# Shifted products of a convolution kernel without the columns and rows beyond an image

## The edit

In the second convolution the two side taps (`b` 0 and 2) read and write 2 x 208 columns instead of 2 x 224; the source has no zero columns any more and they are not cleared, and the middle tap comes first, as it opens the bank with all 448 columns. In the last stage a product whose shift leaves the image drops the 16 columns of each row, or the whole row, that lie beyond it; the first product into each bank keeps its full width and reads the zeros. Numbers of products and weight loads stay as they are. Of the 1,584 matmuls of the second convolution 1,056 get 416 columns. Of the 5,040 main matmuls of the last stage 2,128 keep 448 columns, 2,500 get 416, 140 get 224 and 272 get 208.

```diff
 def conv2(nc, w2, y, stats, mv, tmp, coef, pv):
...
-        v_hi = sb("b_v_hi", [P, 2, MT, v_cols], F32R)
-        v_lo = sb("b_v_lo", [P, 2, MT, v_cols], F32R)
+        v_whole = v_f[:, :, :, :].rearrange("p k b w -> p (k b w)")
+        v_hi = sb("b_v_hi", [P, 2, MT, 2 * ROW], F32R)
+        v_lo = sb("b_v_lo", [P, 2, MT, 2 * ROW], F32R)
...
-        def moving(v, g, k, col):
-            at = v[:, g % 2, k, col * NB:]
-            return bass.AP(at.tensor, at.offset, [at.ap[0], [ROW + NB, 2], [1, ROW]])
...
+        def product(to, w, v, b, **flags):
+
+            width = ROW - NB * abs(b - 1)
+            at, source = NB * max(1 - b, 0), NB * max(b - 1, 0)
+            return nc.tensor.matmul(as_rows(to)[:, :, at:at + width], w, as_rows(v)[:, :, source:source + width], **flags)
...
-            nc.gpsimd.memset(zero[:, :], 0.0).then_inc(pads_done, 1)
-            for v in (v_hi, v_lo):
-                for n in range(3):
-                    at = v[:, :, :, n * (ROW + NB):n * (ROW + NB) + NB]
-                    nc.gpsimd.memset(at.bitcast(F32), 0.0).then_inc(pads_done, 1)
-            pool.wait_ge(pads_done, 7)
+            nc.gpsimd.memset(zero[:, :], 0.0).then_inc(zero_done, 1)
+            pool.wait_ge(zero_done, 1)
...
-                nc.scalar.activation(padded(v_hi, g, 1), v_f[:, :, :, :], ACT.Copy).then_inc(hi_done, 1)
+                nc.scalar.activation(halves_of(v_hi, g), v_whole, ACT.Copy).then_inc(hi_done, 1)
...
-            pe.wait_ge(pads_done, 7)
...
-                    steps = [(w, v, k, b) for k in range(MT) for b in range(3)
+                    steps = [(w, v, k, b) for k in range(MT) for b in (1, 0, 2)
                              for w, v in ((w_hi, v_hi), (w_lo, v_hi), (w_hi, v_lo))]
                     for at, (w, v, k, b) in enumerate(steps):
-                        ins = nc.tensor.matmul(banks_of(g)[m][:, 0:COLS], w[:, k, of, b, m * P:(m + 1) * P],
-                                               moving(v, g, k, b), start=at == 0, stop=at == len(steps) - 1)
+                        ins = product(banks_of(g)[m][:, 0:COLS], w[:, k, of, b, m * P:(m + 1) * P], v[:, g % 2, k, :], b,
+                                      start=at == 0, stop=at == len(steps) - 1)
...
+def inside(ring, tile, r, shift, whole):
+
+    dr, dc = shift
+    if whole:
+        return two_rows(ring, tile, r + dr, NB + NB * dc), slice(0, 2), slice(0, ROW)
+    first, last = max(r + dr, 0), min(r + 1 + dr, H - 1)
+    width, to = ROW - NB * abs(dc), NB * max(-dc, 0)
+    a, b = row_at(tile, first), row_at(tile, last)
+    at = ring[:, a, NB + NB * max(dc, 0):]
+    rows = [[(b - a) * ROWP, 2]] if last > first else []
+    return bass.AP(at.tensor, at.offset, [at.ap[0], *rows, [1, width]]), slice(first - r - dr, last - r - dr + 1), \
+        slice(to, to + width)
...
+        def shifted_product(to, w, side, tile, r, shift, whole, **flags):
+            source, rows, cols = inside(side, tile, r, shift, whole)
+            return nc.tensor.matmul(place_in(to, rows, cols), w, source, **flags)
...
-                        ins = nc.tensor.matmul(hid(o, j), w[p % 2][rows, WPP + 2 * o + odd, :],
-                                               two_rows(side[rows], tile, r + dr, NB + NB * dc),
-                                               start=o == 0 and n == 0, stop=o == 1 and n == 2)
+                        first = o == 0 and n == 0
+                        ins = shifted_product(hid(o, j), w[p % 2][rows, WPP + 2 * o + odd, :], side[rows], tile, r,
+                                              shift, first, start=first, stop=o == 1 and n == 2)
...
-                    ins = nc.tensor.matmul(hid(o, j), w[p % 2][:, o * OCT + j, :],
-                                           two_rows(side, tile, r + dr, NB + NB * dc),
-                                           start=o == 1 and n == 0, stop=o == 0 and n == 2)
+                    first = o == 1 and n == 0
+                    ins = shifted_product(hid(o, j), w[p % 2][:, o * OCT + j, :], side, tile, r, shift, first,
+                                          start=first, stop=o == 0 and n == 2)
...
-                        ins = nc.tensor.matmul(hid(1, j), w[p % 2][half, OCT + j, :],
-                                               two_rows(side[half], tile, r + dr, NB + NB * dc),
-                                               start=first and n == 0, stop=False)
+                        ins = shifted_product(hid(1, j), w[p % 2][half, OCT + j, :], side[half], tile, r, shift,
+                                              first and n == 0, start=first and n == 0, stop=False)
```

More of the change, by code:

```diff
@@ L380, in conv2 @@
 def conv2(nc, w2, y, stats, mv, tmp, coef, pv):
-    v_cols = 2 * (ROW + NB) + NB
     with ExitStack() as c:
@@ L403, in conv2 @@
         w_in = [sem(f"b_w_in{k}") for k in range(MT)]
-        w_step, w_round, pads_done = sem("b_w_step"), sem("b_w_round"), sem("b_pads_done")
+        w_step, w_round, zero_done = sem("b_w_step"), sem("b_w_round"), sem("b_zero_done")
         bn_step, sqrt_in, sqrt_out, bn_done = sem("b_bn_step"), sem("b_sqrt_in"), sem("b_sqrt_out"), sem("b_bn_done")
@@ L438, in banks_of, with halves_of @@
             return bank[g % 4]
-        def padded(v, g, col):
-            at = v[:, g % 2, 0, col * NB:]
-            return bass.AP(at.tensor, at.offset, [at.ap[0], [v_cols, MT], [ROW + NB, 2], [1, ROW]])
-        def moving(v, g, k, col):
-            at = v[:, g % 2, k, col * NB:]
-            return bass.AP(at.tensor, at.offset, [at.ap[0], [ROW + NB, 2], [1, ROW]])
-        as_rows = lambda a: a.rearrange("p (b w) -> p b w", w=ROW)
+        as_rows = lambda a: a.rearrange("p (b w) -> p b w", w=ROW)
+        def halves_of(v, g):
+            return v[:, g % 2, :, :].rearrange("p k n -> p (k n)")
+        def product(to, w, v, b, **flags):
+            width = ROW - NB * abs(b - 1)
+            at, source = NB * max(1 - b, 0), NB * max(b - 1, 0)
+            return nc.tensor.matmul(as_rows(to)[:, :, at:at + width], w, as_rows(v)[:, :, source:source + width], **flags)
         @block.sync
@@ L567, in lo @@
                 dve.wait_ge(hi_done, g + 1)
-                nc.vector.tensor_tensor(padded(v_lo, g, 1), v_f[:, :, :, :], padded(v_hi, g, 1).bitcast(F32),
-                                        ALU.subtract).then_inc(lo_done, 1)
+                nc.vector.tensor_tensor(halves_of(v_lo, g), v_whole, halves_of(v_hi, g).bitcast(F32), ALU.subtract)\
+                    .then_inc(lo_done, 1)
             def transformed(g):
@@ L576, in transformed @@
                     dve.wait_ge(sums_done, sums_of(g))
-                    nc.vector.scalar_tensor_tensor(v_f[:, :, :, :].rearrange("p k b w -> p (k b w)"), sums[:, 0, :],
+                    nc.vector.scalar_tensor_tensor(v_whole, sums[:, 0, :],
                                                    FOUR[f][0], sums[:, 1, :], op0=ALU.mult, op1=ALU.add)\
@@ L1076, in acc, with place_in @@
             return banks[2 * o + half][:, 0:ROW]
+        def place_in(a, rows, cols):
+            at = as_rows(a)
+            return at[:, rows.start, cols] if rows.stop - rows.start == 1 else at[:, rows, cols]
+        def shifted_product(to, w, side, tile, r, shift, whole, **flags):
+            source, rows, cols = inside(side, tile, r, shift, whole)
+            return nc.tensor.matmul(place_in(to, rows, cols), w, source, **flags)
         def columns(half):
@@ L1358, in rest_products @@
                         j, tile = 2 * q + odd, o + (q + 1) % 2
-                        dr, dc = SHIFTS[shift_of(p * WPP + o * OCT + j, 2 * p + tile == KT)]
+                        shift = SHIFTS[shift_of(p * WPP + o * OCT + j, 2 * p + tile == KT)]
                         rows = slice(q * QUARTER, (q + 1) * QUARTER)
-                        ins = nc.tensor.matmul(hid(o, j), w[p % 2][rows, WPP + 2 * o + odd, :],
-                                               two_rows(side[rows], tile, r + dr, NB + NB * dc),
-                                               start=o == 0 and n == 0, stop=o == 1 and n == 2)
+                        first = o == 0 and n == 0
+                        ins = shifted_product(hid(o, j), w[p % 2][rows, WPP + 2 * o + odd, :], side[rows], tile, r,
+                                              shift, first, start=first, stop=o == 1 and n == 2)
                         if o == 1 and n == 2:
@@ L1369, in main_products @@
                 tile = o if j in (0, 1) else o + 1 if j in (6, 7) else WT + o
-                dr, dc = SHIFTS[shift_of(p * WPP + o * OCT + j, tile == 2 and p == PASSES - 1)]
+                shift = SHIFTS[shift_of(p * WPP + o * OCT + j, tile == 2 and p == PASSES - 1)]
                 for n, (w, side) in enumerate(((w_hi, v_hi), (w_lo, v_hi), (w_hi, v_lo))):
-                    ins = nc.tensor.matmul(hid(o, j), w[p % 2][:, o * OCT + j, :],
-                                           two_rows(side, tile, r + dr, NB + NB * dc),
```

(11 more changed lines are left out.)

## The program it belongs to

```python
# layer 0
out = relu(bn(conv(x, w1, b1, 1, 0)))        # 1x1, 1024 -> 256
out = relu(bn(conv(out, w2, b2, 1, 1)))      # 3x3, padded, 256 -> 256
out = bn(conv(out, w3, b3, 1, 0))            # 1x1, 256 -> 1024
x = relu(x + softplus(residual_scale) * out)
# layer 1: the image and its eight shifts, zeros beyond the border
per_g = perceive(x).reshape(b, 64, 9 * 16, 14, 14)
hdn = relu(einsum('bmchw,mdc->bmdhw', per_g, w1) + b1)     # 144 -> 128 for each model
dx = einsum('bmdhw,mcd->bmchw', hdn, w2) + b2              # 128 -> 16 for each model
x = x + dx
```

## The kernel as it stood

| what | value |
|---|---|
| time, median of 3 runs | 2765.66 us (2765.01 to 2774.81) |
| profiled execution, its own time | 2770.43 us |
| its span | 2768.7 us |
| granted TensorE clock, mean | 0.991 |
| TensorE busy (matmul; weight load) | 98%; 81% |
| VectorE, ScalarE, GpSimd busy | 73%, 53%, 24% |
| chain that ended last | TensorE 65%, of it main products 38%, output products 13%, quarter products 12%, half products 3% |

### Profiler output for the unedited kernel

The page is one execution under the profiler, slowest core; times in us unless marked ns, Lnnn a source line. Parts: engine busy times, 40 slices in busy tenths (PEclk is TensorE's granted clock), DMA queues, the critical chain, the costliest instruction groups (busy, mean ns, idle before and its releaser), DMA issues.

```text
span 2768.7 us, 56700 instructions
## 1 busy us (share of the span) xinstructions
PE 2703.1 (98%) x22528; PEld 2250.3 (81%) x22528; DVE 2022.7 (73%) x2976; ACT 1472.8 (53%) x2446; POOL 677.3 (24%) x589
## 2 busy tenths in 40 slices
PE   8999799997999799999999999999999999999999
PEld 8999699997999677887787778777877887777777
DVE  5555677666556788877778877777877787777775
ACT  4443422215666555656555655565555655555564
POOL 0000554530000322232222223222322232223221
PEclk9999999999999899999999999999999999999999
DMA  6554000003565655555555455555555555555552
GB/s 234 192 192 141 35 1 1 1 1 121 186 225 205 199 191 171 172 179 164 168 183 189 165 170 172 179 164 186 180 175 167 169 179 167 167 166 172 177 161 75
DMA packets 250485, 425.18 MB, mean 154 GB/s; under 512 B 17160, under 2 KB 247560, under 8 KB 250120
## 3 DMA queue, kind: packets, MB, share of 16 engines
q1 hardware_dynamic: 250248, 421.93, 45.9%
HBM read 319.09 MB, written 102.78 MB: 152 GB/s over the span
## 4 chain that ended last, share of the span: by engine, by line
PE 65%; DMA 1%; SPq 0%; DVE 0%; issue 0%; DVEq 0%
PE d_bank L1372 38%; PE d_bank L1444 13%; PE d_bank L1361 12%; PE d_bank L1385 3%; DMA coef_spill<-coef 0%; DMA y<-y_spill 0%; SPq L1164 0%; DVE y L1317 0%; SPq L1134 0%; DVE y L1272 0%; DVE d_y_res L1287 0%; SPq L1146 0%; DVE d_v L1279 0%; SPq L1115 0%; DVE d_res L1300 0%
## 5 line engine op out<-in xcount | busy, mean ns | idle before, releaser
L1372 PE MATMUL d_bank<-d_v,d_w_hi 128*128 128x448 f32 x3360 | 988.5, 370 | 2.5 <-ACT y L1238 1.7
L1238 ACT ACTIVATE y<-d_bank,par 128x448 f32<-128x448 f32 (+1 forms) x1008 | 559.3, 590 | 525.0 <-PE d_bank L1361 272.7
L1317 DVE TENSOR_SCALAR y<-d_bank,par 128x448 f32<-128x448 f32 x896 | 580.8, 680 | 349.4 <-PE d_bank L1372 212.5
L1201 POOL CAST d_v<-d_v 64x896 fp32r<-64x896 f32 x448 | 502.1, 1121 | 1296.7 <-ACT y L1222 1267.0
L1372 PEld LDWEIGHTS d_bank<-d_v,d_w_hi 128*128 128x128 f32 x3360 | 631.5, 188 | 91.6 <-issue 34.9
L1372 PE MATMUL d_bank<-d_v,d_w_lo 128*128 128x448 f32 x1680 | 616.0, 367 | 0.0
L1444 PE MATMUL d_bank<-y,d_w_out 128*32 128x224 f32 x7168 | 364.7, 355 | 2.9 <-DVE y L1317 0.4
L1361 PE MATMUL d_bank<-d_v,d_w_hi 32*128 32x448 f32 x3584 | 333.7, 401 | 16.1 <-DVE d_v L1279 16.1
L1372 PEld LDWEIGHTS d_bank<-d_v,d_w_lo 128*128 128x128 f32 x1680 | 315.9, 188 | 25.0
L1444 PEld LDWEIGHTS d_bank<-y,d_w_out 128*32 128x32 f32 x7168 | 210.6, 109 | 151.5 <-ACT y L1238 69.5
L1272 DVE SCALAR_TENSOR_TENSOR y<-y,coef 128x448 f32<-128x448 f32 x336 | 291.3, 894 | 9.3 <-DMA y<-y_spill 9.2
(11 more groups left out here) (123 smaller groups left out, 3269.1 us busy)
## 6 DMA issues: line engine op xcount, KB each, us to landing
y<-x_dram SPq DMA_DIRECT2D x84, 672.0 KB, 5.0
y<-y_spill SPq DMA_DIRECT2D x84, 672.0 KB, 6.4
y_spill<-c_y SPq DMA_DIRECT2D x28, 1792.0 KB, 6.3
d_x_res<-xr_dram SPq DMA_DIRECT2D x112, 448.0 KB, 6.1
out_dram<-d_res SPq DMA_DIRECT2D x224, 224.0 KB, 2.0
a_x<-x_dram SPq DMA_DIRECT2D x26, 1792.0 KB, 7.0
d_y_res<-y_spill SPq DMA_DIRECT2D x112, 112.0 KB
y<-x_dram SPq DMA_DIRECT2D x28, 448.0 KB, 3.7
```

The lines of the kernel that those rows point to most:

```text
L1201: nc.gpsimd.tensor_copy(two_rows_of_tiles(ring[half], WT, 2, r), two_rows_of_tiles(ring[half], tile, 2, r)).then_inc(mix_done, 1)
L1238: nc.scalar.activation(h[:, n % HB, cols], hid(pos // OCT, k % OCT)[:, cols], ACT.Relu, bias=pv("hid_b")[:, k:k + 1]).then_inc(h_act, 1)
L1317: nc.vector.tensor_scalar(h[:, n % HB, :], hid(pos // OCT, k % OCT), pv("hid_b")[:, k:k + 1], 0.0, ALU.add, ALU.max).then_inc(h_dve, 1)
L1372: ins = nc.tensor.matmul(hid(o, j), w[p % 2][:, o * OCT + j, :], two_rows(side, tile, r + dr, NB + NB * dc), start=o == 1 and n == 0, stop ...
```

## On the chip

Change in run time: -3.1%.

| | before | after |
|---|---|---|
| time, median | 2768.55 us (2765.01 to 2774.81, 4 runs) | 2681.02 us (2677.16 to 2689.11, 4 runs) |
| ratio | 1 | 0.9685, 95% interval 0.9654 to 0.9717 |
| span of the profiled execution | 2768.7 us | 2676.5 us |
| second convolution, first to last product | 330.2 us | 320.7 us |
| third convolution (unchanged) | 279.1 us | 274.4 us |

The changed kernel is 87.5 us faster by the medians, 92.2 us by the profiled spans. Of the spans' difference 78.9 us lie in the last stage, 9.5 us in the second convolution and 4.7 us in the third, whose code is the same. A stage's time runs from the start of the first to the start of the last product that writes its banks.

A forecast was written before the change was run, and what follows sets the result against it. TensorE, by the columns it streams, was taken as the bound; savings of 15, 36, 25 and 8 us sum to 84 us, less 10 us for waits on VectorE, giving 2,692 us, between 2,668 and 2,762 us.

The forecast's parts named there:

- Streaming or weight loads: Second convolution's pitch: 448 columns streaming, 203 ns, was taken as bound; if loads bound it, time stays 2,766 us.
- Main products of 416 columns: Last stage: 2,500 main products each lose 32 columns, 14.5 ns, saving 36 us.
- Short products: Last stage: 412 main products keeping 208 or 224 columns lose 33 to 100 ns each, 14 to 41 us, say 25.
- Waits of the short steps: Last stage: VectorE, busy 73% over the whole span, is waited for more often in short steps; 10 us taken back.
- Quarter products: Last stage: they run four at a time, the widest sets the time, and they give some 8 us.
- Second convolution: 1,056 products of the second convolution each lose 32 columns, 14.5 ns, saving 15 us.
- The other side: Last stage: products under half width stream worse, 0.37 us each, costing 120 us against 51 gained; about 2,835 us; slower 0.11.

## Looking back

### Why the prediction was right, and where terms missed

Forecast were 2,692 us, between 2,668 and 2,762 us; measured were 2,681 us. The main cause of the gain is that TensorE bounds both stages and its pitch, the time from the start of one product to the next, follows the columns that stream: of the 92.2 us between the profiled spans 78.9 us lie in the last stage and 9.5 us in the second convolution. The forecast had 59 us (36, 25 and 8, less 10 for waits) and 15 us for them. So the mechanism held, but its terms missed in both directions and in part cancel.

Summed from start to start, the last stage's main products take 69.8 us less than before, its quarter products (four side by side, 32 rows each) 8.6 us less and its half products (64 rows) 3.8 us less; its output products, which the change leaves alone, take 3.3 us more. Mean pitches of the low x high main products in the traces of the last stage, in us (384 columns from a kernel that leaves out 32 columns more):

```
columns          448     416     384     224     208
pitch          0.205   0.190   0.176   0.108   0.105
cols at 2.4G   0.187   0.173   0.160   0.093   0.087
difference     0.018   0.017   0.016   0.015   0.018
```

Each such product costs its columns at 2.4 GHz and some 15 to 18 ns more, so 32 columns are worth 14 to 15 ns, where the forecast had 14.5. The Trainium skill, "TensorE: Matmul & The Clock Gate", section "Back-to-back issue gap", has N / 2.4 plus 2.5 ns for the isolated gap of a warm array. In this case's stream, with a weight load for each product, the slope agrees; the addend does not, and the measurement decides. At the low clock (1.2 GHz; granted clock 0.50 from 315.4 to 316.4 us) products of 416 columns in the changed kernel's second convolution start 0.34 to 0.35 us apart. The Trainium skill has N / 1.2 for it in the same section, and 347 ns for 416 columns agrees with the trace.

```profile
315.39 0.55 PE L450 MATMUL b_m<-b_v_lo,b_w_hi 128*128 128x416 f32 x1
315.74 0.55 PE L450 MATMUL b_m<-b_v_hi,b_w_hi 128*128 128x416 f32 x1
316.08 0.55 PE L450 MATMUL b_m<-b_v_hi,b_w_lo 128*128 128x416 f32 x1
```

**Streaming or weight loads.** The forecast had to choose, since before the change a load of 0.188 us and a hand-over of 0.015 us make the same 0.203 us as the columns. It chose streaming, because after an idle time a second load began 0.17 us behind the first, before the first one's recorded end. That step was right: products of 208 columns start 0.105 us apart although their loads are recorded as 0.19 us, and with another 32 columns taken from each 416-column main product the kernel fell from 2681.02 to 2648.06 us. It drew too high a bound from the same row, though: 0.17 us as the load's least time was a reading at the low clock, and the short products show that no such floor acts down to 0.105 us.

**Main products of 416 columns, forecast 36 us.** The size was right. With only the side columns dropped in the last stage, that stage became 48.6 us shorter. In that kernel 2,772 main products have 416 columns, 40 us at 14.5 ns. Summed from start to start, main products gave 37.9 us of the 48.6, quarter products 7.1 us and half products 3.0 us.

**Short products, forecast 25 us, within 14 to 41 us.** This term was too small. The 25 us lay between a load bound of 0.17 us and none; these products show no such bound. Counted as the forecast counts, from 448 columns, 272 products fall from 0.205 to 0.105 us and 140 from 0.205 to 0.108 us: 41 us before waits, the upper end. Dropping the rows beyond the image gave 29.5 us on top of the side columns. For this step alone, with the 272 starting from 0.190 us, the pitches give 36.7 us, and quarter and half products took 2.2 us less; some 9 us of the sum did not arrive.

**Waits of the short steps, forecast 10 us back.** The 9 us that did not arrive are of this size. 3.9 us of them lie in the output products: they take 356.6 us from start to start with the side columns alone dropped and 360.5 us with the rows dropped too. The rest, 5.5 us, lies between main products. Not all of that need be waits: the high x high and high x low products of 208 columns start 0.110 to 0.115 us apart, not 0.105. Three steps of the changed kernel in a row, by windows (busy us and instructions of each engine): a middle one, the last rows of a batch, the first rows of the next, and a fourth window with the step behind:

```profile
core 0: us, PE busy (x) PEld busy (x) DVE busy (x) ACT busy (x) POOL busy (x), PEclk, DMA share, GB/s
1440.51:1456.30 15.79, 15.79 (x160) 12.83 (x160) 12.96 (x21) 9.56 (x18) 4.49 (x4) 1.00 0.65 210
1456.30:1470.87 14.57, 14.53 (x165) 11.88 (x163) 12.37 (x21) 9.51 (x18) 4.62 (x4) 1.00 0.51 171
1470.87:1486.00 15.13, 14.92 (x160) 11.92 (x160) 13.40 (x22) 9.28 (x17) 4.49 (x4) 1.00 0.51 164
1486.00:1502.00 16.00, 15.57 (x154) 12.46 (x154) 13.44 (x21) 9.25 (x17) 4.49 (x4) 1.00 0.63 207
```

In the middle step TensorE never stops. Around the first rows it stands 0.21 us in one window and 0.43 us in the next, and VectorE is busy 13.40 of 15.13 us. The chain of waits in this stretch, all TensorE before, now passes through VectorE's evictions:

```profile
1459.58 2.94 PE d_bank L1095 x23
1462.57 0.57 issue
...
1463.67 0.68 DVE y L1336
...
1464.86 0.44 DVE y L1336
...
1472.93 0.68 DVE y L1336
1473.61 0.14 issue
1473.75 0.96 PE d_bank L1462 x16
```

An eviction empties a bank into `y`; the last three lines show one that ends and output products (L1462) that start behind it. That VectorE's evictions are what ends these waits is read from the chain; no run with a faster eviction was made.

**Quarter products, forecast 8 us.** The size was right: with their full width put back the kernel took 2687.32 us and the last stage 7.5 us more than with it cut. The widest of four products that run together sets their time, so narrowing only some of the four is lost.

**Half products, not in the forecast.** They gave 3.8 us, by the starts.

**Second convolution, forecast 15 us.** This term was too large: 9.5 us were measured. The forecast let all 1,056 narrowed products save 14.5 ns. The windows of this stage, before, then after, then with the second convolution alone changed (window, its us, TensorE's busy us and products, granted clock, DMA share, GB/s):

```profile
290.00:400.00 110.00, 99.31 (x477) 0.96 0.02 7
400.00:600.00 200.00, 200.00 (x985) 1.00 0.00 1
```

```profile
290.00:400.00 110.00, 99.36 (x475) 0.92 0.02 9
400.00:600.00 200.00, 200.00 (x1028) 1.00 0.00 1
```

```profile
290.00:400.00 110.00, 96.46 (x479) 0.96 0.02 10
400.00:600.00 200.00, 200.00 (x1028) 1.00 0.00 1
```

From 400 us on TensorE is full in all three, and 1,028 products fit where 985 did, 4.4% more. Over the 225 us that the kernel before has left in this stage that makes 9.4 us, the whole of the gain. It is 12.7 ns for each narrowed product (8.5 ns over all, two of three being narrowed), a little under the forecast's 14.5 ns. Until 400 us all three have made the same number of products, 475 to 479: here TensorE waits for operands that VectorE prepares, 12.3 us ahead of the first product and up to 2.3 us at a time after it in the kernel before, and narrower products only make it wait sooner. The kernel with this convolution alone changed shows it plainly, with 96.46 us busy where 99.31 were before, at the same granted clock of 0.96. The changed kernel's clock was lower there, 0.92; as the stage took 320.7 us at 0.92 and 320.3 us at 0.96, the clock is not the cause. A look at the idle time of TensorE by stretch, not over the whole stage, would have come close: two thirds of the some 1,107 products behind 400 us, at 14.5 ns, are an estimate of 10.7 us. The new layout has no share: with narrow products on the old padded layout the stage took 319.7 us.

**Not in the forecast: 4.7 us in the third convolution**, which the change does not touch. It about cancels what the second convolution fell short of its term, which is luck. What is left between the forecast's gain of 74 us and the 92.2 us between the spans (87.5 us by the medians) is the last stage, 20 us above its 59, most of it in the short products. What is known of the third convolution stands in the section on the hardware.

**The other side.** A worse rate for products under half width would have made 2,835 us. It did not occur: products of 208 columns start 0.105 us apart, where this rival had 0.37 us, and cost the same per column as 448, plus the same 15 to 18 ns.

### What to carry to other kernels

When a recorded weight load is as long as the pitch, the two durations cannot say which one bounds; look for a load that begins before the one ahead is recorded as done, or cut columns and see whether the pitch follows. In a stage that TensorE bounds, columns that only add zeros are worth their share of the stream, as long as the product stays full for the first write of its bank; among products that run side by side on parts of the array, only cuts of the widest count. Count the saving only over the stretches where TensorE has no idle time.

### What the runs showed of the hardware

- A low x high main product, with a weight load of its own, costs its columns at 2.4 GHz plus 15 to 18 ns, from 208 to 448 columns; at the low clock 416 columns take 0.34 to 0.35 us and the addend is not seen.
- In the third convolution, which is the same code in all kernels, 448-column products come at one of two paces:

```profile
700.00:900.00 200.00, 200.00 (x969) 1.00 0.56 204
```

```profile
700.00:900.00 200.00, 200.00 (x988) 1.00 0.57 208
```

The first is before, 0.206 us a product, the second after, 0.202 us, both at full granted clock without idle time. All three kernels with the old last stage took 279.0 to 280.4 us for it, all five with the new one 273.9 to 274.4 us, whatever their second convolution was. The first convolution, unchanged too, has a mean of 0.203 us for its 448 columns in all eight kernels, so the odd pace is the slower one. So it goes with the last stage's code or with what that moves elsewhere; what it is was not found, and no run was made for it.
